# Two token norms moved one or two slots forward, a power placed between GpSimd's products, and two sets of transposes put ahead of spreads

### What is the reference?

```python
x = x + _L0_conv_ref(_ln_c(x), ...)       # 3x3 windows: norm, qkv, softmax, projection, norm
t = t + _L0_ffn_ref(_ln_t(t), ...)        # first token norm (lnA), top 2 of 8 experts
x = x + _L1_conv_ref(_ln_c(x), weight)    # second token norm (lnB), 20 steps over the channels
t = t + _L1_ffn_ref(_ln_t(t), W, V, ...)  # third token norm (lnC), x W^T, batch norm, scan
# the scan, 4096 steps:
yt = jax.nn.sigmoid(wx_t + yt @ Vt)
```

### Which lines change?

The slots of the second and third norm are lowered by one or two, GpSimd does the second norm's power after seven of its twelve products, and in slot SOFT the variances' and the scores' transposes come ahead of two spreads on TensorE, the softmax's shift ahead of the last variance and one window on VectorE.

```diff
-        A_SLOTS, B_SLOTS, C_SLOTS = (0, 1, 3, 4, 6, 7), (28, 29, 30, 31, 33, 34), (36, 36, 38, 39, 42, 43)
+        A_SLOTS, B_SLOTS, C_SLOTS = (0, 1, 3, 4, 6, 7), (28, 29, 30, 31, 32, 33), (35, 35, 37, 38, 40, 41)
...
-        XA, XB, STATS = 27, 35, 45
+        XA, XB, STATS = 27, 34, 43
...
-                    products(m, range(len(BY_POOL)))
+                    products(m, range(7))
                 if back:
                     pl.wait_ge(S["gs_ready"], j + 1)
                     power("lnB", rs[:], var[:], j)
+                if front:
+                    products(m, range(7, len(BY_POOL)))
...
                     if s == SOFT:
                         if main:
                             rs_spread(i, 0, front)
+                            turn_var(i, 1)
+                        if front:
+                            turn_scores(m)
+                        if main:
                             rs_spread(i, 1, front)
-                            turn_var(i, 1)
                             rs_spread(i, 2, front)
                             var_y(i, WINS - 1)
-                        if front:
-                            turn_scores(m)
...
                         if main:
                             vary_part(i, 1)
                             window_std(i, 0)
+                        if front:
+                            soft_shift(m)
+                        if main:
                             vary_part(i, 2)
                             window_std(i, 1)
-                        if front:
-                            soft_shift(m)
```

### Where does the old version spend its time?

One profiled execution on the slowest core, in us unless ns is written; L12 is line 12 of the kernel. 1 busy time (PEld: TensorE's weight loads), 2 busy tenths in 40 slices (PEclk: granted clock), 3 DMA queues, 4 the chain that ended last, 5 costly groups with the idle time before them and its releaser, 6 DMA issues.

```text
span 8267.9 us, 171358 instructions
## 1 busy us (share of the span) xinstructions
PE 7317.4 (89%) x61900; PEld 3632.4 (44%) x62605; DVE 4762.0 (58%) x8044; ACT 2333.0 (28%) x6594; POOL 3624.7 (44%) x2669
## 2 busy tenths in 40 slices
PE   6888888888888888888888888888889999999998
PEld 3444444444444444444444444444444444444444
DVE  5777777777777777777777877787600000000000
ACT  1222222222222222222222222222223333333333
POOL 4555655565656565656555655665400000000000
PEclk8999999999999999999999999999999999999999
DMA  0000000000000000000000000000000000000000
GB/s 14 12 12 17 12 12 12 17 12 12 12 17 12 12 12 16 13 12 12 16 13 12 12 16 13 12 12 16 9 23 23 23 23 23 23 23 23 23 23 18
DMA packets 149313, 128.85 MB, mean 16 GB/s; under 512 B 16024, under 2 KB 116512, under 8 KB 149280
## 3 DMA queue, kind: packets, MB, share of 16 engines
q1 hardware_dynamic: 149280, 128.43, 5.1%
HBM read 78.07 MB, written 50.33 MB: 16 GB/s over the span
## 4 chain that ended last, share of the span: by engine, by line
PE 39%; issue 33%; POOL 13%; DVE 10%; DMA 2%; ACT 2%; DVEq 0%; POOLq 0%; SPq 0%; ACTq 0%
POOL prod_p L497 10%; PE ps L552 7%; PE ps L766 5%; PE ps L717 4%; PE ps L835 3%; PE ps L803 2%; PE ps L639 2%; POOL rs L485 2%; DMA out<-hs 2%; PE ps L558 2%; DVE win L1204 1%; DVE win L1208 1%; POOL hs L364 1%; DVE win L1174 1%; PE ps L593 1%
## 5 line engine op out<-in xcount | busy, mean ns | idle before, releaser
L497 POOL TENSOR_TENSOR prod_p<-q,k_pad 128x512 f32<-128x512 f32 x768 | 1130.6, 1507 | 558.9 <-DVE win L1208 550.3
L336 PE MATMUL ps<-spread,ident_b 128*128 128x512 bf16 x3415 | 1329.2, 390 | 0.2 <-issue 0.2
L294 DVE TENSOR_SCALAR ps<-hs,tiny 128x256 f32<-128x256 f32 x128 | 94.0, 735 | 2117.0 <-ACT hs L348 2112.0
L328 PE MATMUL ps<-hs,v_rec 128*32 128x8 f32 x32768 | 1019.0, 187 | 213.4 <-ACT hs L348 208.3
L348 ACT ACTIVATE hs<-ps 128x8 f32<-128x8 f32 x4096 | 725.3, 177 | 1521.2 <-PE ps L328 1521.2
L328 PEld LDWEIGHTS ps<-hs,v_rec 128*32 128x32 f32 x32768 | 646.0, 108 | 1114.5 <-ACT hs L348 1114.1
L364 POOL TENSOR_TENSOR hs<-hs 128x256 f32<-128x256 f32 x128 | 109.4, 855 | 2136.5 <-ACT hs L348 2136.5
L485 POOL TENSOR_TENSOR rs<-var,minus_half 128x4 f32<-128x4 f32 (+1 forms) x256 | 373.2, 1458 | 1357.2 <-DVE var L1059 1319.2
L1322 DVE TENSOR_TENSOR ev<-ps,v_pad 128x512 f32<-128x512 f32 x1280 | 859.3, 685 | 147.8 <-PE ps L717 139.6
L717 PE MATMUL ps<-eT,spread 120*128 120x512 bf16 x2752 | 733.5, 380 | 129.8 <-DVE ev L1322 106.9
L538 POOL TENSOR_TENSOR rsy<-vary,minus_half 128x16 f32<-128x16 f32 (+1 forms) x192 | 433.3, 2268 | 557.3 <-DVE vary L1158 557.3
(11 more groups left out here) (217 smaller groups left out, 11568.6 us busy)
## 6 DMA issues: line engine op xcount, KB each, us to landing
xh<-x_halo SPq DMA_DIRECT2D x64, 384.0 KB, 3.3
xres<-x_halo SPq DMA_DIRECT2D x64, 256.0 KB, 3.4
xb_scratch<-xb SPq DMA_DIRECT2D x64, 256.0 KB, 3.6
wx_scratch<-wx SPq DMA_DIRECT2D x64, 256.0 KB, 2.0
hs<-wx_scratch SPq DMA_DIRECT2D x32, 512.0 KB, 3.9
hs<-xb_scratch SPq DMA_DIRECT2D x32, 512.0 KB, 4.2
out<-hs SPq DMA_DIRECT2D x32, 512.0 KB, 5.0
ok<-valid SPq DMA_DIRECT2D x64, 20.0 KB, 1.7
```

The lines of the kernel that those rows point to most:

```text
L328: m = pe.matmul(psZ[32 * g:32 * g + 32, h, IMGS * j:IMGS * (j + 1)], v_rec[:, 32 * g:32 * g + 32], prev, start=False, stop=True, skip_grou ...
L336: pe.matmul(ps[:, 7, :], ident_b[:], spread[:, 0:4, :], start=True, stop=True, skip_group_check=True)
L497: pl.tensor_tensor(rows(prod_p[:, n % POOL_RING, :]), rows(q[:]), head_shift(k_pad, SEQ[BY_POOL[n]]), ALU.mult).then_inc(S["prod_pool"], 1)
```

### How long did it take before?

| | before |
|---|---|
| time, median of 3 (us) | 8272.67 (8271.38 to 8275.65) |
| profiled execution (us) | 8269.63 |
| its span (us) | 8267.9 |
| TensorE busy | 7317.4 us, 89% |
| VectorE busy | 4762.0 us, 58% |
| GpSimd busy | 3624.7 us, 44% |
| ScalarE busy | 2333.0 us, 28% |

### What did the forecast say?

The prediction took a 92.2 us loop of some 63 rounds, with TensorE waiting in order for late operands, as the bound; an earlier softmax, mostly given back at the reciprocal, left 0.3 us per round, 19 us: 8254 us, range 8212 to 8290.

### What happened to the run time?

The kernel needs nearly the same time, 0.42% more.

The changed kernel takes 8307.56 us (8301.07 to 8315.10) against 8272.02 us (8271.15 to 8275.65): a ratio of 1.0042, 95% interval 1.0029 to 1.0055. It is 35.5 us slower; the forecast was 19 us faster.

A forecast was written before the change was run, and what follows sets the result against it.

The forecast's parts named there:

- Softmax 2.9 us and reciprocal 2.3 us sooner: In each round the softmax starts about 2.9 us sooner; its VectorE chain grows 0.6 us, so the reciprocal ends 2.3 sooner.
- the second norm's earlier power: Products' stretch: GpSimd's power no longer holds TensorE 1.25 us, but the normalized tile does about 1 us; 0.2 us won.
- the third norm's first matmul moving in: This 1.06 us matmul moves from ahead of the softmax into the products' stretch, netting 0.9 us.
- Most of it given back at the reciprocal: TensorE waits for the third norm's tile behind the 1.94 us reciprocal, reaching the windows at 3117.2 instead of 3116.15.
- so 0.3 us per round is left, 19 us in all: Net gain per loop round after the reciprocal's wait and a 1.4 us shorter remainder.
- slower case: Softmax starts only 2 us sooner, so the reciprocal's wait costs 0.6 us a round: 8310 us; chance of slower 0.23.

### Why was the prediction wrong?

**The cause.** The change moves the third norm's broadcast, normalized tile and product from slots 42 and 43 to 40 and 41, where VectorE does the tile behind the softmax's 1.94 us reciprocal. TensorE works through its program in order and stands 2.2 us for that tile in every round (137.7 us in 63 waits; before, 0.8 us once), and in two of five rounds its clock then falls to half. With these three steps, and the statistics behind them, put back alone, and all the rest of the change kept, the kernel took 8104.8 us: they cost 202.7 us of the 8307.6, and the rest of the change had won 168.6 us against the 8273.4 measured beside that run. With only VectorE's order turned round, the tile ahead of the reciprocal, it took 8135.7 us.

**The cost has two parts.** With eight matmuls that nobody reads put into TensorE's stand, the tile coming no sooner, it took 8238.5 us. So 69.1 us (8307.6 less 8238.5) is clock that the idle stand loses. The other 133.7 us (8238.5 less 8104.8), 2.1 us per round, is nearly all the stand's own length.

**Softmax 2.9 us and reciprocal 2.3 us sooner: right in mechanism, too small.** In a round without half clock they came 3.65 and 3.10 us sooner. What was missing is in the products' stretch (the products q*k and their sums over heads). The forecast won 0.2 us there by the second norm's earlier power and charged 0.16 us for the third norm's first matmul moving in (1.06 less 0.9), so the last sum over heads would have come 0.04 us sooner; it came 0.94 us sooner. TensorE waited 0.69 us for the second norm's tile where about 1 us was forecast.

**Most of it given back at the reciprocal: right.** The forecast was that TensorE goes on with the window sums only after reciprocal, tile and product, 3.35 us later if the reciprocal came no sooner, and then has 1.4 us less to do: 1.95 us a round given back. Measured, the shortest round takes 91.07 us, and 89.06 us with the third norm's three steps put back: 2.01 us. Of the measured 3.10 us this leaves about 1.1 us; the rounds without half clock are 1.08 us shorter than the 92.15 of before. The three steps moved alone, in the kernel before, with no gain to set against them, made the shortest rounds 2.05 us longer and the time 8450.6 us.

**The step that failed: "so 0.3 us per round is left, 19 us in all".** The sum has no term for TensorE's clock: it prices the new wait by its length alone and takes all rounds to run as before, where every round is 92.12 to 92.19 us long. They don't: two of five lose the clock behind the stand, and two of five, one of them the same, lose more of it at the start of the window norms (slot 28 on). The mean round is 92.84 us, 1.77 us above the shortest, so a gain of 1.08 us became a loss of 0.69 us. The undersized gain hid part of this: by the dependencies alone the kernel would have been faster than forecast. The forecast's slower case named 8310 us, near the measured 8307.6, but for a softmax that starts only 2 us sooner; it started 3.65 us sooner, so that number was met by luck.

**The clock as the trace shows it.** Granted clock in stretches of 2 us is 1.00 or, inside a drop, 0.50 (2.4 and 1.2 GHz), with values between at the edges. The Trainium skill ("TensorE: Matmul & The Clock Gate", "Part 1: The HAM clock gate (the "warmup" mystery)") says that the gate has only these two ratios and that lack of work brings the lower one; its section "HAM oscillation — how this bites in real kernels" tells of waits between bursts that start each burst slow. The trace agrees in part: with the stand filled, the drops behind it were gone. But the same 2.2 us stand was followed by a drop in two of five rounds only. The same holds of a 2.74 us wait ahead of the window norms: a drop followed it in each of seven rounds of the kernel before, and in three of five rounds of the changed kernel. The longer drop there is not the stand's doing alone: with the three steps put back, and no stand, 11 of 55 rounds still have it, which costs those rounds 1.9 us each. What sets which rounds lose the clock, and how long the drop at the window norms lasts, stays open.

### What carries over to other kernels?

A step moved earlier on one engine must be checked against what stands ahead of it in the other engine's order: here a tile that had slack in slot 43 fell behind a reciprocal in slot 41, and one swapped pair of instructions on VectorE was worth 172 us. A new wait on TensorE can cost twice, by its length and by the clock behind it, here 134 and 69 us, so a sum of durations from a profile at one clock is not the whole price. When rounds of a loop stop being equally long, list their lengths before anything else; here the shortest showed the dependencies, and the others the clock.

### What was not expected of the hardware?

The drops follow a pattern of five rounds (91.07, 93.00, 91.07, 92.77, 96.29 us) in a loop whose work is the same in each. Half clock at the start of the window norms was free when short: with the stand filled, rounds with about 3 us of it and rounds with none both took 91.1 us. It cost 1.9 us when about twice as long (93.0 us rounds there; 90.97 against 89.06 us with the third norm's broadcast, tile and product put back). Eight matmuls a round that compute nothing useful made the changed kernel 69 us faster. GpSimd's power for the second norm (128x4) took 2.53 us behind the last product, while VectorE did a 2.27 us row sum, and 1.02 us in its new place; that the row sum held it was not tried.
